# Attention: the maximum of the next scores ahead of this unit's reciprocal, and the product with the cosines one unit later

## The edit

Three calls in VectorE's list change places. The mask and maximum of unit u+1 come ahead of the reciprocal of unit u. The product of a projected bank with the cosines, until now in the unit of its projection, comes one unit later, right ahead of the addition of the product with the sines. No operation, shape or buffer differs.

```diff
 def one_round(it, b):
     for u in range(NU):
         after, before = unit_after(it, b, u), unit_before(it, b, u)
-        invert(it, u)
         if after:
             row_max(*after)
+        invert(it, u)
         if before:
             copy_halves(dve, before[0], before[2], 0)
         for x in ropes(it, u - 2):
             rest_turned(it, b, x)
         for x in ropes(it, u - 1):
+            times_cos(it, x)
             add_turned(it, x)
-        for x in ropes(it, u):
-            times_cos(it, x)
         if splits(it, b, u):
             split_weights(it + 1)
```

## The program it belongs to

```python
q = q * cos + _rotate_half(q) * sin
k = k * cos + _rotate_half(k) * sin
...
scores = jnp.einsum('bhqd,bhkd->bhqk', q, k) * scale
mask = iq >= ik - WIN
scores = jnp.where(mask[None, None, :, :], scores, -inf)
attn = jax.nn.softmax(scores, axis=-1)
out = jnp.einsum('bhqk,bhkd->bhqd', attn, v)
...
return out @ Wo.T
```

## Baseline

| | |
|---|---|
| time, median of 3 runs | 3288.65 us (3286.99 to 3299.08) |
| the profiled execution's own time | 3298.29 us |
| its span in the profile | 3296.5 us |
| mean granted TensorE clock | 0.925 of full speed |
| TensorE busy, 400 to 700 us (attention) | 269.63 us of 300 |
| VectorE busy, same stretch | 184.05 us |
| ScalarE busy, same stretch | 134.43 us |
| GpSimd busy, same stretch | 175.35 us |

### One profiled run, no edit

One profiled execution on the slowest core, in us unless ns is written; L12 is line 12 of the kernel. 1 busy time (PEld: TensorE's weight loads), 2 busy tenths in 40 slices (PEclk: granted clock), 3 DMA queues, 4 the chain that ended last, 5 costly groups with the idle time before them and its releaser, 6 DMA issues. The chain is left out here.

```text
span 3296.5 us, 50055 instructions
## 1 busy us (share of the span) xinstructions
PE 2782.7 (84%) x16112; PEld 2206.1 (67%) x16112; DVE 2200.8 (67%) x3777; ACT 1649.5 (50%) x3284; POOL 1356.7 (41%) x1263
## 2 busy tenths in 40 slices
PE   6988998999889719991479999999999972888898
PEld 5666766666667519991358888888888851555598
DVE  5666556566665327664579999999999968333354
ACT  4434444344343204440357877777777741334443
POOL 3545556556464230003126666666666642000100
PEclk9999999999999859995689999999999985999899
DMA  4000000000000132322322333333333221222222
GB/s 145 1 7 6 17 8 1 22 7 1 13 1 1 50 127 97 113 69 62 98 72 98 122 113 107 117 116 104 120 110 110 94 87 38 64 65 71 82 102 90
DMA packets 168553, 224.63 MB, mean 68 GB/s; under 512 B 12384, under 2 KB 137312, under 8 KB 163424
## 3 DMA queue, kind: packets, MB, share of 16 engines
q1 hardware_dynamic: 165216, 213.02, 19.5%
q0 software_dynamic: 3072, 8.39, 0.8%
HBM read 178.38 MB, written 42.99 MB: 67 GB/s over the span
## 5 line engine op out<-in xcount | busy, mean ns | idle before, releaser
L759 POOL TENSOR_TENSOR attn_probs<-attn_probs,attn_rinv 128x1024 f32<-128x1024 f32 (+6 forms) x256 | 355.7, 1396 | 312.7 <-DVE attn_rinv L609 303.5
L687 ACT ACTIVATE attn_probs<-attn_score,attn_nmax 128x1024 f32<-128x1024 f32 (+6 forms) x256 | 213.7, 835 | 242.0 <-DVE attn_nmax L604 235.6
L502 PE MATMUL attn_score<-attn_kT,attn_qT 128*128 128x512 f32 (+3 forms) x1248 | 309.7, 377 | 15.8 <-ACT attn_probs L687 15.4
L483 PE MATMUL attn_bank<-attn_pT,attn_V 128*128 128x512 f32 (+3 forms) x832 | 318.2, 534 | 0.9 <-ACT attn_pT L564 0.9
L751 POOL TENSOR_TENSOR attn_rs<-attn_raw,attn_in_rope 64x512 f32<-64x512 f32 x160 | 238.9, 1493 | 191.2 <-ACT attn_raw L664 184.9
L1826 ACT ACTIVATE ssm_decay<-ssm_decay,ssm_tab 128x128 f32<-128x128 f32 x1024 | 312.2, 392 | 0.0
L512 PE MATMUL attn_tbank<-main_ident,attn_probs 128*128 128x128 f32 x1376 | 206.5, 284 | 85.1 <-DVE attn_pT L562 67.7
L483 PEld LDWEIGHTS attn_bank<-attn_pT,attn_V 128*128 128x128 f32 x832 | 159.8, 196 | 151.8 <-issue 131.2
L502 PEld LDWEIGHTS attn_score<-attn_kT,attn_qT 128*128 128x128 f32 x1248 | 217.9, 191 | 54.2 <-issue 10.5
L1743 PE MATMUL ssm_ybank<-ssm_wout,ssm_yg 128*128 128x256 f32 x1024 | 245.5, 383 | 2.5 <-issue 2.5
L512 PEld LDWEIGHTS attn_tbank<-main_ident,attn_probs 128*128 128x128 f32 x1376 | 161.5, 145 | 124.0 <-issue 52.7
(11 more groups left out here) (283 smaller groups left out, 6214.1 us busy)
## 6 DMA issues: line engine op xcount, KB each, us to landing
ssm_decay<-sums_rows SPq DMA_DIRECT2D x128, 512.0 KB, 3.7
ssm_eacb<-decay_rows SPq DMA_DIRECT2D x224, 128.0 KB, 3.1
ffn_w_in<-moe_w_dram SPq DMA_DIRECT2D x16, 1024.0 KB, 6.1
logit_rows<-soft_logits SPq DMA_DIRECT2D x32, 512.0 KB, 3.2
comb_logits<-logit_rows SPq DMA_DIRECT2D x16, 1024.0 KB, 4.8
moe_in<-disp_zeros SPq DMA_DIRECT2D x4, 1280.0 KB, 8.5
ffn_rows<-moe_in SPq DMA_DIRECT2D x8, 640.0 KB, 7.1
moe_out<-ffn_result SPq DMA_DIRECT2D x8, 640.0 KB, 6.4
```

The source lines that it names most:

```text
L483: last = nc.tensor.matmul(out[:, q0:], V[b][:, j, :], pT[c][:, j, q0:], start=(j == 0), stop=(j == nb - 1))
L502: last = nc.tensor.matmul(score[u % 2][:, c0:c1], qp[:, i * P:(i + 1) * P], kp[:, c0:c1], start=(n == 0), stop=(n == 2))
L687: nc.scalar.activation(probs[u % NP][:, 0:keys_of(i)], score[u % 2][:, 0:keys_of(i)], ACT.Exp, bias=nmax[:, u % NP:u % NP + 1], scale=1.0, ...
L759: nc.gpsimd.tensor_tensor(row, row, rinv[:, u % NP:u % NP + 1].broadcast_to([P, keys_of(i)]), ALU.mult)\
```

## Expected

The prediction took TensorE to bound the kernel in attention, up to about 1150 us. It counted on winning half of TensorE's 81.9 us of waits, about 40 us, giving 3249 us, with a range from 3220 to 3283 us.

## Timing with the edit

Change in run time: +1.9%.

The changed kernel takes 3353.95 us (median of 4 runs, 3344.49 to 3356.52), the kernel before 3293.34 us in the same comparison: a ratio of 1.0188, 95% interval 1.0169 to 1.0208. It is slower by about 60 us, outside the predicted range and on the other side of it. The profiled execution's span grew from 3296.5 to 3354.7 us, by 58.2 us. Nearly all of that lies in attention: its last row maximum starts at 1149.54 us after 1094.28 us, 55.3 us later.

The account below looks back on a forecast made before the run.

Parts of the forecast that it names:

- TensorE is the limit: In attention, up to about 1150 us: TensorE's products run back to back, and only the time it waits can be won.
- VectorE's waits for the raw copy and for the exponential: In attention: 90.0 us ahead of the products with the cosines and 30.9 us ahead of reciprocals, 120.9 us that fall.
- half of the 81.9 us: TensorE's waits on VectorE's order, 67.7 us for copies and 14.2 us for exponentials: half won, about 40 us, an estimate.
- the one such unit that the prediction looked at: Product with the cosines waits 1.26 us, everything behind it slides, and TensorE's transposes start after 4.41 us idle.
- The contention costs VectorE 44 us: Product with the cosines beside GpSimd's sines: at 1270 ns instead of 693 ns, 76 of them cost VectorE 44 us more.
- The late reciprocal mostly fits: Reciprocal and GpSimd's normalization also wait for the next scores; the transposes needing them stand two units later; no size given.
- The strongest way to the slow side: Late reciprocals pile up before GpSimd's sines; 256 units each lose TensorE 0.1 us net, about 3315 us; slower: chance 0.08.

## Looking back

### Why the prediction was wrong

The forecast was 3249 us (3220 to 3283), 40 us faster; measured were 3353.95 us, 60 us slower (ratio 1.0188, 1.0169 to 1.0208).

**The main cause.** With the maximum ahead of the reciprocal, only a copy out of PSUM stands between the reciprocal and VectorE's operations on two SBUF operands (subtraction, product with the cosines, addition). The reciprocal releases GpSimd's normalization (the product of a row of probabilities with it), which reads SBUF for 0.6 to 1.9 us, so the two collide unit after unit; the cosines, moved to the same place, collide with the sines too. The three operations grew from 226.4 to 309.4 us, the next unit's maximum and copies came later, and TensorE's wait for those copies rose from 67.7 to 93.0 us. Two runs show it. With GpSimd's products replaced, but for 8 columns, by fills that read no SBUF, the same change made the kernel faster, 3215.52 us against 3244.20 us. With the reciprocal moved further back, behind those three operations, so that the normalization runs under the next mask and maximum (which read PSUM), the time was that of the kernel before: 3295.39 us, ratio 0.9999 (0.9987 to 1.0011).

The Trainium skill, page "SBUF — State Buffer", section "SBUF: two separate sides", says that VectorE and GpSimd share a pair of SBUF ports under an exclusive lock, which a VectorE operation with two SBUF inputs contends for only against a GpSimd operation that reads SBUF. The traces agree: these three operations took 0.67 to 0.69 us alone, 1.84 to 1.86 us in the mean for the additions and subtractions that start beside a normalization, and 0.68 to 0.69 us beside a fill. All 89 of those beside a normalization ended 0.55 us after it, as an exclusive lock would have it.

**Step by step.**

- *TensorE is the limit and its waits are what can be won.* Right. Its idle time in attention rose by 41.2 us and its busy time by 14.1 us, together the 55.3 us by which the last maximum came later.
- *VectorE's waits for the raw copy and for the exponential fall, 120.9 us, and that gives back half of the 81.9 us in which TensorE waits for VectorE's copies and for the exponentials.* The first half came true: 0.8 us of those waits are left. The second did not. With the cosines alone moved, the 90 us for the raw copy were gone as well and the time was unchanged (ratio 1.0007): VectorE waited longer for scores and exponentials, and took longer for the product. Half of the 81.9 us was guessed from VectorE's total, not read from the units in which TensorE waits. In the one such unit that the prediction looked at, where TensorE idled 4.41 us, VectorE's subtraction and addition just before had taken 1.74 and 1.95 us beside GpSimd, 2.3 us more than alone, against a wait of 1.26 us for the raw copy.
- *The contention costs VectorE 44 us, on the cosines, against the 120.9 us.* This is the step that failed. The cosines were well sized (+41.8 us), but the subtraction, which the change does not touch, grew by 35.9 us (77.3 to 113.2 us), and the addition by 5.3 us: 83.0 us, nearly twice the term. The order before had the mask and the maximum between the reciprocal and these operations, about as long as a normalization, and the sum did not see that the change takes this cover away. Nor is the right size enough: 83.0 us against 120.1 us of waits would still be a gain. The two cannot be set off against each other, since other waits grew as those went (VectorE's wait for scores from 152.7 to 245.2 us), while the longer operations stand ahead of the next copies that TensorE waits for. With the fills in place of GpSimd's products the same change gained 28.7 us, so by that pair the contention that the change adds costs about 89 us (an estimate: 28.7 and the 60.6 us lost).
- *The late reciprocal mostly fits.* Right for TensorE, which waits 6.2 us for GpSimd instead of 4.7 us. The strongest way to the slow side was named as late reciprocals piling up in front of GpSimd, with 3315 us; the time did go that way, but for another reason.

**What stays open.** The halves alone cost 18 us (maximum ahead of the reciprocal, 3312.28 against 3294.11 us) and 1 us (cosines one unit later); together they cost 60. That the operations of both halves collide in the same units is seen in the timeline (at 735 to 742 us, cosines, addition and subtraction took 1.75, 1.96 and 2.01 us); how the remaining 41 us divide among units was not measured apart.

### What to carry to other kernels

Look at what an instruction releases, not only at what it waits for: a reciprocal of 0.15 us that starts a 1.9 us GpSimd product decides what VectorE may do well in the next 1.9 us. Put VectorE's PSUM-reading work (maxima, copies out of PSUM) right behind such a release, and its two-operand SBUF work where GpSimd is idle. And count a wait as won only where the trace shows that the limiting engine is waiting behind it.

### What the runs showed of the hardware

GpSimd's products cost time even in the kernel before: with fills in their place it took 3244.20 us instead of 3295.20 us.

Of an operation of VectorE on two SBUF operands and a product of GpSimd, the one that starts second is held up. In the changed kernel that is mostly VectorE's operation: all 89 subtractions and additions that started beside a normalization ended 0.55 us after it. In the kernel before, the product with the cosines started first and kept its 0.69 us, and GpSimd paid: the 76 halves of the sines that started beside such an operation took 1.72 us in the mean, the other 76 took 1.26 us. What reads PSUM is not held up: in the changed kernel the maxima over 1024 keys took 1.22 us beside GpSimd's products and 1.21 us without.

A part of the 14.1 us by which TensorE's busy time in attention rose is its clock. In one stretch of the changed kernel TensorE idled 2.57 and then 1.75 us for VectorE's copies (up to 743.62 us), and the granted clock was at 0.50 (1.2 GHz) from 743 to 748 us (windows view: stretch, length, busy us of PE, PEld, DVE, ACT and POOL, granted clock, DMA share, GB/s):

```profile
743.00:748.00 5.00, 4.38 (x18) 3.98 (x19) 3.15 (x9) 1.72 (x5) 2.46 (x2) 0.50 0.02 3
```

and eight transposes took 1.97 us in it, against 1.09 us at 710 us in the kernel before, where the clock was at 1.00. In the changed kernel 17 of 54 such groups took over 1.3 us, all of them at a mean granted clock of 0.73 or less, and in the kernel before 7 of 64. From 60 us to the last row maximum the clock was at 0.50 for 75 us in the changed kernel and for 61 us in the kernel before. So a wait can cost TensorE more than its own length.
